# A rotary attention stage turned channel-major, with four score banks shared in a row

**Profile.** The page is one execution under the profiler, slowest core; times in us unless marked ns, Lnnn a source line. Parts: engine busy times, 40 slices in busy tenths (PEclk is TensorE's granted clock), DMA queues, the critical chain, the costliest instruction groups (busy, mean ns, idle before and its releaser), DMA issues. The chain is left out here.

```text
span 1535.7 us, 36107 instructions
## 1 busy us (share of the span) xinstructions
PE 1468.2 (96%) x11968; PEld 1242.2 (81%) x11968; DVE 1189.8 (77%) x2191; ACT 918.4 (60%) x1801; POOL 971.8 (63%) x1000
## 2 busy tenths in 40 slices
PE   5999999999999979999999599999999999999996
PEld 3777777777777759999999588888888888888885
DVE  5899999999999965444444488888888888888884
ACT  3899999999999964443444244444444444444452
POOL 5888888888888854444444155656665555566654
PEclk8999999999999979999999799999999999999998
DMA  9100000000000000000000000000000000000000
GB/s 340 40 1 0 0 0 4 17 17 18 17 14 17 10 1 1 1 0 0 0 0 2 13 12 9 13 16 16 15 15 15 11 10 15 15 15 15 16 12 15
DMA packets 28874, 28.60 MB, mean 19 GB/s; under 512 B 6912, under 2 KB 27520, under 8 KB 28544
## 3 DMA queue, kind: packets, MB, share of 16 engines
q1 hardware_dynamic: 28800, 27.63, 5.7%
HBM read 23.42 MB, written 4.19 MB: 18 GB/s over the span
## 5 line engine op out<-in xcount | busy, mean ns | idle before, releaser
L1232 POOL TENSOR_TENSOR rot_roped<-rot_r 128x512 f32<-128x512 f32 x128 | 165.0, 1289 | 228.2 <-DVE rot_r L1142 228.1
L347 POOL TENSOR_TENSOR att_y<-att_e,att_rows 128x1024 f32<-128x1024 f32 x128 | 242.9, 1898 | 14.7 <-DVE att_rows L263 8.4
L336 POOL TENSOR_TENSOR att_half<-att_e 128x512 f32<-128x512 f32 x128 | 163.2, 1275 | 65.0 <-ACT att_e L462 64.8
L270 DVE TENSOR_REDUCE att_mx<-bank 128x4 f32<-128x512 f32 x256 | 173.4, 677 | 32.4 <-PE bank L574 31.4
L280 DVE TENSOR_TENSOR att_e<-bank,att_mx 128x512 f32<-128x512 f32 x256 | 169.7, 684 | 2.2
L454 ACT ACTIVATE att_pT<-bank 128x512 uint8<-128x512 f32 x256 | 147.8, 611 | 38.8 <-PE bank L585 38.7
L585 PE MATMUL bank<-cst,att_y 128*128 128x128 f32 x1024 | 152.0, 282 | 2.4 <-POOL att_y L347 2.1
L99 PE MATMUL bank<-ff_h_high,ff_w_high 128*128 128x256 f32 x512 | 146.7, 287 | 6.3 <-DVE ff_h_low L746 6.3
L462 ACT ACTIVATE att_e<-att_e,att_sc 128x1024 f32<-128x1024 f32 x128 | 149.9, 1171 | 2.2 <-DVE att_e L280 2.2
L1249 POOL TENSOR_TENSOR rot_e<-rot_e,rot_rows 128x512 f32<-128x512 f32 x128 | 130.6, 1043 | 28.1 <-DVE rot_rows L1115 28.1
L831 ACT ACTIVATE ff_gl<-bank,col 128x256 f32<-128x256 f32 x128 | 60.6, 473 | 146.0 <-PE bank L99 146.0
(11 more groups left out here) (157 smaller groups left out, 4398.1 us busy)
## 6 DMA issues: line engine op xcount, KB each, us to landing
att_cT<-in_ctxT SPq DMA_DIRECT2D x32, 128.0 KB, 2.0
rot_cT<-in_ctxT SPq DMA_DIRECT2D x32, 128.0 KB, 2.1
out<-rot_fin SPq DMA_DIRECT2D x32, 128.0 KB, 1.7
xs<-in_x SPq DMA_DIRECT2D x1, 3200.0 KB, 16.1
ff_w<-in_ff_w SPq DMA_DIRECT2D x1, 2048.0 KB, 11.7
ff_w<-in_ff_w SPq DMA_DIRECT2D x1, 1024.0 KB, 14.0
Wq<-in_Wq SPq DMA_DIRECT2D x1, 1024.0 KB, 15.3
Wk<-in_Wk SPq DMA_DIRECT2D x1, 1024.0 KB, 11.5
```

The source lines that it names most:

```text
L270: dve.tensor_reduce(mx[p][:, 4 * g:4 * g + 4], bank_s[g % 2][:, :].rearrange("q (h k) -> q h k", h=4), AX.X, ALU.max).then_inc(max_ready, 1)
L336: pool.tensor_tensor(half[:, hs, :], e[(r - 2) % 4][:, hs, 0:P // 2], e[(r - 2) % 4][:, hs, P // 2:P], ALU.add).then_inc(half_ready, 1)
L347: pool.tensor_tensor(y[p][:, hs, :], e[(r - 3) % 4][:, hs, :], rows[p][:, 2, hs, None].to_broadcast([P, 8, P]), ALU.mult).then_inc(y_ready, 1)
L1232: pool.tensor_tensor(roped[p][:, n % 2, half * BANK:(half + 1) * BANK], r1[n % 2][:, :], r2[n % 2][:, :], ALU.add).then_inc(rope_ready, 1)
```

**Starting point.**

| | before |
|---|---|
| median of 3 runs (lowest to highest) | 1531.99 us (1528.01 to 1533.76) |
| the profiled execution, its span | 1537.47 us, 1535.7 us |
| PE busy, share of the span | 1468.2 us, 96% |
| DVE busy | 1189.8 us, 77% |
| POOL busy | 971.8 us, 63% |
| ACT busy | 918.4 us, 60% |
| chain that ended last: PE | 39%, DVE 1% |
| mean granted TensorE clock | 0.979 of full |

**Task.**

```python
q = (decoder_query @ Wq).reshape(B, Sq, H, Dh)          # B 32, Sq 128, H 16, Dh 64
k = (encoder_key_value @ Wk).reshape(B, Skv, H, Dh)
v = (encoder_key_value @ Wv).reshape(B, Skv, H, Dh)
q = rope(q)      # r1 = x1 * cos - x2 * sin; r2 = x2 * cos + x1 * sin; x1, x2 = even, odd channels
k = rope(k)      # the angle depends on the token and on the pair of channels
q = q.transpose(0, 2, 1, 3) * (1.0 / sqrt(Dh))
k, v = k.transpose(0, 2, 1, 3), v.transpose(0, 2, 1, 3)
scores = einsum('bhqd,bhkd->bhqk', q, k)
scores = where(mask[:, None, None, :], scores, -1e9)
attn = softmax(scores, axis=-1)
out = einsum('bhqk,bhkd->bqhd', attn, v).reshape(B, Sq, H * Dh) @ Wo
x = decoder_query + out
mu, var = mean(x, -1), var(x, -1)
y = (x - mu) * rsqrt(var + 0.001) * ln_gamma + ln_beta
```

**Modification.** Queries and keys are projected with channels on the partitions: the weights are the stationary operand, their columns reordered so that the even and the odd channels of four heads at a time lie in separate blocks of 128. Two batches are projected together (queries in even steps, keys in odd ones), each product 256 columns wide. The rotation then works on whole blocks with tables per channel and token, and its result is already what the scores take, so that the transposes of queries and keys and their copies go. A score is now two products over 32 rows, and four heads sit on four row groups with four banks. The same four banks then take the transposed probabilities, and the first two the applied values; values are projected into a bank of their own. The scaled tables for masked keys go, the scale moves into the exponential, and the residual sum is written in place.

```diff
-        bank_p = sh.bank[1:4]
-        bank_s = sh.bank[4:6]
-        bank_t = sh.bank[6:8]
+        bank_p = sh.bank[1:3]
+        bank_s = sh.bank[3:7]
+        bank_v = sh.bank[7]
...
                 def rope(n):
...
+                    odd = r % 2
+                    turned = (qT, kT)[odd][r // 2 % 2][:, n, :]
...
+                    dve.wait_ge(qk_done, 4 * t + n + 1)
+                    wait_from(dve, rope_ready, 4 * t + n - 1)
+                    if n == 0:
+                        wait_from(dve, scores_done, t - 2 - odd)
+                    dve.tensor_tensor(turned.rearrange("p (ai t) -> p ai t", t=P),
+                                      bank[:, :].rearrange("p (ai t) -> p ai t", t=P),
+                                      cos[:, None, :].to_broadcast([P, 4, P]), ALU.mult).then_inc(r1_ready, 1)
+                    dve.tensor_tensor(r2[n % 2][:, :].rearrange("p (a i t) -> p a i t", a=2, i=2),
+                                      bank[:, :].rearrange("p (a i t) -> p a i t", a=2, i=2)[:, ::-1, :, :],
+                                      sin.rearrange("p (a t) -> p a t", a=2)[:, :, None, :]
+                                      .to_broadcast([P, 2, 2, P]), ALU.mult).then_inc(r2_ready, 1)
...
                 denominators()
+                residual_and_next()
                 row_max(0)
                 row_max(1)
-                copy_x()
                 subtract(0)
+                row_max(2)
                 subtract(1)
+                subtract(2)
+                row_max(3)
+                subtract(3)
                 rope(0)
                 high_context()
-                tables()
                 rope(1)
-                row_max(2)
-                residual()
-                row_max(3)
-                subtract(2)
-                subtract(3)
-                low_x()
                 rope(2)
                 low_out(0)
+                low_x()
                 low_out(1)
                 rope(3)
...
+                def project(n):
...
+                    wait_from(pe, r2_ready, 4 * t + n - 1)
+                    w, src = (wq, wk)[odd], (xT, cTs)[odd][pp]
+                    for a in range(2):
+                        c = n * 2 * P + a * P
+                        for k in range(KD):
+                            mm = split_products(pe, bank_p[n % 2][:, a * 2 * P:(a + 1) * 2 * P],
+                                                [x[:, k, c:c + P] for x in w],
+                                                [x[:, k, :, :].rearrange("c i t -> c (i t)") for x in src],
+                                                start=(k == 0), stop=(k == KD - 1))
+                    mm.then_inc(qk_done, 1)
+
+                def scores():
+
+                    b, p, i = t - S_SC, (r - S_SC) % 2, r % 2
...
+                    pe.wait_ge(rope_ready, 4 * (b - i) + 8)
+                    pe.wait_ge(mask_row_ready, b + 1)
+                    wait_from(pe, sub_ready, 4 * b)
+                    wait_from(pe, o_low, 2 * (t - S_AV))
+                    q, k = qT[(r - S_SC) // 2 % 2], kT[(r - S_SC) // 2 % 2]
+                    groups = [slice(HALF * j, HALF * (j + 1)) for j in range(G)]
+                    for j, g in enumerate(groups):
+                        pe.matmul(bank_s[j][:, :], ones[g, :], maskrow[p][g, None, :].to_broadcast([HALF, C, P]),
+                                  start=True, stop=False)
+                    for c in range(C):
+                        for a in range(2):
+                            at = slice((2 * a + i) * P, (2 * a + i + 1) * P)
+                            for j, g in enumerate(groups):
+                                mm = pe.matmul(bank_s[j][:, c * P:(c + 1) * P], q[g, c, at], k[g, c, at],
+                                               start=False, stop=(c == C - 1 and a == 1))
+                    mm.then_inc(scores_done, 1)
+
+                def turn_probs(i):
+                    b, p = t - S_AV, (r - S_AV) % 2
...
+                    pe.wait_ge(y_ready, 4 * b + i + 1)
+                    pe.wait_ge(sub_ready, upto(4 * (t - S_SC) + i + 1, 4 * B))
+                    for j in range(4):
+                        mm = pe.transpose(bank_s[i][:, j * P:(j + 1) * P], e[p][:, 4 * i + j, :], ident)
+                    mm.then_inc(pT_done, 1)
+
+                def apply(i):
+
+                    b = t - S_AV
...
+                    pe.wait_ge(pT_ready, 4 * b + 4)
+                    for j in range(HB):
+                        h = HB * i + j
+                        mm = pe.matmul(bank_s[i][h % 2 * HW:(h % 2 + 1) * HW, j // 2 * P:(j // 2 + 1) * P],
+                                       v[(r - S_AV) % 4][:, h * HW:(h + 1) * HW], pT[:, slot(h), :],
+                                       start=True, stop=True)
+                    mm.then_inc(o_done, 1)
...
-                project_qk(0)
-                turn_bank("qk", 0)
-                scores(0)
-                project_qk(1)
-                turn_bank("qk", 1)
-                turn_bank("qk", 2)
+                score_banks(0)
                 project_v(0)
-                turn_bank("qk", 3)
-                turn_bank("p", 0)
-                scores(1)
-                turn_bank("p", 1)
-                project_qk(2)
+                project(0)
+                project(1)
+                score_banks(1)
                 turn_x()
-                turn_bank("p", 2)
-                turn_bank("p", 3)
+                score_banks(2)
+                score_banks(3)
+                score_banks(4)
+                project(2)
+                score_banks(5)
+                score_banks(6)
+                project(3)
                 project_v(1)
-                turn_bank("o", 0)
-                turn_bank("o", 1)
-                project_qk(3)
                 project_output(0)
                 project_output(1)
```

More of the change, by code:

```diff
@@ L29 @@
 EPS1 = 0.001
+MASKED = 2.0 ** 66
 COLS = dict(ln1_g=0, ln1_b=2, ln2_g=4, ln2_b=6, ln3_g=8, ln3_b=10, ff_b1=12, d1=28, d2=32)
 NCOL = 36
-CONST = dict(ident=0, cos=128, sin=192, cosq=256, sinq=320, even=384, odd=385, mhalf=387, eps0=388, eps1=389, part=390)
-NCONST = 393
+CONST = dict(ident=0, cos=128, sin=256, even=512, odd=513, mhalf=514, eps0=515, eps1=516, part=517)
+NCONST = 520
 ROWS = dict(a1_bo=0, a2_bo=1, ff_b2=2)
@@ L932, in rotary_attention @@
         HB = BANK // HW
-        mask_u8 = sb("mask_u8", [P, B], U8)
+        G = P // (HW // 2)
+        C = H // G
+        HALF = HW // 2
+        PARTS = ("high", "low")
+        neg = sb("neg", [P, 2])
         mask_bytes = [sb(f"mask_bytes{i}", [P, P], U8) for i in range(4)]
-        mcol = sb("mcol", [P, B])
-        neg = sb("neg", [P, 2])
         maskrow = [sb(f"maskrow{i}", [P, P], BF16) for i in range(2)]
         ones = sb("ones", [P, P], BF16)
[L939 to L944, removed]
+        xc = sb("xc", [P, D])
+        xT = [[sb(f"xT{i}_{n}", [P, KD, 2, P], F32R) for n in PARTS] for i in range(2)]
+        cTs = [[sb(f"cTs{i}_{n}", [P, KD, 2, P], F32R) for n in PARTS] for i in range(2)]
         cT = [sb(f"cT{i}", [P, KD, P]) for i in range(2)]
-        tabk = [sb(f"tabk{i}", [P, 2, HW]) for i in range(2)]
-        r1 = [sb(f"r1_{i}", [P, BANK]) for i in range(2)]
         r2 = [sb(f"r2_{i}", [P, BANK]) for i in range(2)]
-        roped = [sb(f"roped{i}", [P, 2, E]) for i in range(2)]
-        qT = [sb(f"qT{i}", [P, KE, P]) for i in range(2)]
-        kT = [sb(f"kT{i}", [P, KE, P]) for i in range(2)]
+        qT = [sb(f"qT{i}", [P, C, BANK]) for i in range(2)]
+        kT = [sb(f"kT{i}", [P, C, BANK]) for i in range(2)]
         v = [sb(f"v{i}", [P, E]) for i in range(4)]
@@ L979, in rotary_attention @@
         c_low = sem("c_low")
-        tabk_ready = sem("tabk_ready")
         qk_done = sem("qk_done")
@@ L994, in rotary_attention @@
         y_ready = sem("y_ready")
+        pT_done = sem("pT_done")
+        pT_ready = sem("pT_ready")
+        o_done = sem("o_done")
         o_high = sem("o_high")
@@ L1006, in x_of, with slot @@
             return xs[:, bass.ds(b * D, D)]
[L1009 to L1039, removed]
+        def slot(h):
+            return C * (h % G) + h // G
+        S_SC, S_AV, S_Z, S_LN = 2, 3, 4, 5
         def pair_count(b, r, parity):
@@ L1115, in denominators @@
                         dve.reciprocal(rows[p][:, 1, :], rows[p][:, 0, :]).then_inc(row_ready, 1)
[L1117 to L1125, removed]
@@ L1136, in rope @@
[L1136 to L1145, removed]
+                    cos, sin = (cst[:, CONST[x]:CONST[x] + w] for x, w in (("cos", P), ("sin", 2 * P)))
@@ L1149, in row_max @@
                     if live(b):
-                        dve.wait_ge(scores_done, 2 * b + g // 2 + 1)
-                        dve.tensor_reduce(mx[p][:, 4 * g:4 * g + 4],
-                                          bank_s[g % 2][:, :].rearrange("q (h k) -> q h k", h=4),
+                        dve.wait_ge(scores_done, b + 1)
+                        dve.tensor_reduce(mx[p][:, C * g:C * g + C],
```

(188 more changed lines are left out.)

126 lines of the change are left out of this document (24 added, 102 removed).

**Outcome.** New time over old: 0.9774, so faster.

The changed kernel takes 1497.03 us (median of 4 runs, 1493.84 to 1497.93) against 1531.24 us before (median of 4 runs, one more than in the table above): the ratio is 0.9774, 95% interval 0.975 to 0.9798, so 34 us faster. The direction was forecast, but with 9 us in the likeliest case.

A forecast was written before the change was run, and what follows sets the result against it. TensorE was taken to set the rotary stage's pace, 19.9 us a batch. Terms 2.0 - 1.6 - 0.2 - 0.3 gave about -0.1 us, near -0.3 with other hand-overs; times 30, -3 to -9 us: 1522 us, range 1468 to 1540.

The forecast's parts named there:

- The direction: Whole kernel: faster 0.58, within half a per cent 0.26, slower 0.16; about -0.1 to -0.3 us a batch.
- the likeliest case: Whole kernel: 1522 us, from a saving of about 0.3 us a batch, counted 30 times.
- the rate of the score products: TensorE's scores: 62 ns a record stays while records go from 32 to 64 a batch, adding 2.0 us.
- The premise: TensorE's scores: an fp32 product is two neighbouring records on the same rows, which must follow each other.
- The transposes of queries and keys: TensorE's queue: sixteen transposes a batch leave it, saving about 1.6 us.
- The masking products: TensorE, per batch: four products overlap four ways over four row groups instead of two at a time, saving 0.22 us.
- the projections: TensorE, per batch: double the number at half the width costs the same; two fewer fp32 blocks before them save about 0.3 us.
- The case of full overlap: TensorE's scores: four groups overlap fully, no extra cost, batch about 17.7 us, kernel 1468 us; three chances in ten.
- a way to end slower: Four shared banks: TensorE waits 0.7 us a batch for VectorE there, kernel 1545 us; strongest way to end slower.

**Why the size was wrong and the direction right.**

**The main cause of the measured 34 us.** Sixteen transposes a batch left the queue of the engine that set the pace, 1.75 us of 19.8, and the score products that replaced them came free, although their number doubled. Both halves are shown. With sixteen transposes put back the kernel took 1553.5 us against 1497.0; their block lasts 1.66 us in every batch. With the score products issued on two row groups at a time in place of four it took 1530.5 us, and nearly all of the gain was gone.

**The step that failed** was the rate of the score products. The prediction kept 62 ns a record when the heads moved from two to four row groups, and so charged 2.0 us a batch for 32 more records and arrived at 1522 us. It argued that the two records of an fp32 product sit on the same rows, are neighbours in the queue, and so leave little to overlap beyond two. Measured, from one block's start to the next: 52 ns a record with two groups alternating (62 ns in the kernel before, on halves of 64 rows), 29 ns with four. Each set of records on different groups starts together, one set about every 0.11 us. Masking and scores together did not grow by 1.8 us but shrank from 2.42 to 2.10 us. The premise was right, the conclusion was not: with one group at a time records do start singly, 0.112 us apart at full clock, so that two records on the same rows follow each other, but they do not hold back the records of other groups. This could have been seen beforehand in the kernel before. If a product's second record held back the next product, one record would have started alone; yet in windows of 0.03 us two start together at 1210.11 us. The Trainium skill, in "TensorE: Matmul & The Clock Gate", Part 3 on packing small matmuls, says that matmuls on distinct row groups run concurrently, and gives 3.07 times for four of 32 rows and 512 columns. By that, the trace agrees: for fp32 products of 128 columns at full clock, 94 ns a record with one group at a time against 28 ns with four (sets of four 0.112 us apart) are 3.4 times.

**A size that was off even by the prediction's own premise.** 62 ns is 0.99 us over 16 records and holds the hand-over to the next block. In one block of 64 that comes once and not four times, and on two groups they took 3.34 us, not 3.97. So even with no overlap beyond two, masking and scores would have grown by 1.1 us (2.42 to 3.56) and not by 1.8.

**Terms that held.** The transposes of queries and keys were put at 1.6 us and took 1.75 in the queue. The masking products gave the 0.22 us expected of them. For the projections the forecast was no change from doubling their number at half the width, and 0.3 us from two fewer hand-overs; the blocks of queries, keys and values together became 0.17 us shorter.

**The direction** was called with 0.1 to 0.3 us a batch, the difference of terms near 2 us of which the largest was wrong. Had the rate stayed as assumed, there would have been almost nothing to see: with two groups alternating the kernel took 1530.5 us, where the kernel before took 1531.2 beside the changed kernel and 1534.9 beside this one. That the direction came true is in good part luck.

**The term that was missing.** The case of full overlap was in the prediction, with three chances in ten and 1468 us. It was the right mechanism with the wrong end, 29 us too low: the batch was to fall to 17.7 us and came to 18.55. 0.78 us of that is at the transposes of probabilities and the wait behind them, where TensorE stands 0.54 us for VectorE's first rotation; that rotation is behind the residual, the normalising step, four maxima and four subtractions, a run that starts only when the output projection has ended. In seven full batches near the start and the end of the stage the same kernel has no such wait and takes 17.97 us, close to the 17.7. There VectorE's normalising step lasts 0.41 us (in one of the seven it does not run yet); in the 21 batches between them it lasts 0.86 to 1.30 us, held up by GpSimd, and each has the wait. Without this the kernel would take some 12 us less, an estimate from these numbers; no run separates it. With other ready work (the second projection of values) put in the place of the wait the kernel took 1487.8 us, 9 us less; the rest moved to a wait for the last subtraction. The prediction also named a way to end slower: four shared banks making TensorE wait for VectorE by 0.7 us a batch. A wait of nearly that size came, but for another reason, since TensorE waits for a bank of the projections to be read. Only with the projection of values moved forward do the shared banks hold TensorE up, 2.2 us in nine batches. Another 0.23 us went to the output projection and the hand-over behind it: 0.09 us to the hand-over, which now goes to the masking products, and the rest because its records start 0.12 us apart in place of 0.113; no experiment asked why, and it stays open.

**The range.** 1468 to 1540 us held the time. It lay between the two cases, near neither, because the favourable one was paid back in part.

**What to carry to other kernels.**

Before pricing small-contraction products on TensorE, look at how many records start together in windows shorter than the step between sets. Here one set started each 0.11 us, whether it held one, two or four records, so more row groups were free products, so long as neighbours in the queue were on different groups. A price per record that is taken over a short block holds the hand-over behind it; take it apart before multiplying. When the engine that sets the pace loses work, compare what is left with the next chain through the other engines, not with their busy sums: VectorE had 2 us of slack by its sum, and still made TensorE wait. Where such a wait appears, move ready work into it, and expect the next one close behind.

**What was not expected of the hardware.**

TensorE's granted clock can fall while the engine counts as busy all the time. With the score products on one group of 32 rows at a time the block lasted 7.8 us, and the clock went from 1.00 to 0.86 and 0.50 in the second and third window of 5 us, all of them 5.00 us busy; it was back at 1.00 after full-height projections had begun. Records on one group started 0.112 us apart at 1.00 and 0.213 us at 0.50. By an estimate from the share of time at 0.50 that cost this kernel some 130 us of its 1743. The same products on two and on four groups kept 1.00.

VectorE's normalising step (fp32, 128x256, from SBUF to SBUF) has a median of 0.74 us before and 1.05 us after between 1000 and 1400 us. Its length depends on what GpSimd runs beside it. With no GpSimd instruction beside it, it takes 0.41 us. In each of the 21 batches where it was long (0.86 to 1.30 us) it ended 0.146 to 0.148 us after a GpSimd instruction had ended, however long that was still to run: one started at 1203.80 and ended at 1204.90, and the second of GpSimd's four scalings of probabilities had ended at 1204.75. In the kernel before it ended 0.146 to 0.155 us after a GpSimd instruction in 27 batches of 32, and in the other five it had none beside it. Where it began only 0.16 us before such an end, in the short batches, it took 0.41 us. So a GpSimd instruction in progress holds this step up to its end. What ordering the two apart would give was not tested.
